# Reordering the end of the space stage and reading index and gate in place

## What was changed

The diff moves four things. At the end of the space stage the vector engine's order is changed: the rounding of the tile counts comes first, then the last residual sum and norm, interwoven with the choice for the pair before, and the plan and the choice of the last pair come ahead of the first weight copies. ScalarE copies the first expert weights ahead of the last margin, and six filler products on TensorE (twelve matmuls in the trace) are gone. In the expert stage index and gate are read from the input buffer; the copy of them is gone, and the load into a buffer waits for the scaled result (`s.y`) of the tile that was in it, where it waited for the copy (`s.where`). The digits of the first group are loaded into registers once per stage and engine.

```diff
+    def early_tiles(self, dve):
+        self.rounded(dve, 0.5 / P - 0.5)
...
     def early_plan(self, dve):
         v, m = self.nc.vector, self.m
-        self.rounded(dve, 0.5 / P - 0.5)
...
                 r.vector_slots(dve, n.step(-2))
+                r.early_tiles(dve)
                 r.early_plan(dve)
...
-    where = [sb(f"where{j}", ROW - D) for j in range(GROUP)]
...
+    first_owners = {}
...
             row = plan_value(sp, t, ROWS - P)
-            wait(sp, s.where, t + NTILE * turn - GROUP + 1)
+            wait(sp, s.y, t + NTILE * turn - GROUP + 1)
             sp.dma_start(x_in[j][:], rows_in[bass.ds(row, P), :]).then_inc(loaded[j], 16)
...
-        owner = experts_of(dve, 0)
+        owner = first_owners["dve"] = experts_of(dve, 0)
...
-        def destinations(t, j):
-            wait(dve, s.x_t_ps, t + 1)
-            nc.vector.tensor_copy(where[j][:], x_in[j][:, D:]).then_inc(s.where, 1)
-
         def result(t, q, j, owner):
             wait(dve, stored[j], q * 16 + of_slot(j, turn))
             wait(dve, s.y_ps, t + 1)
             nc.vector.tensor_tensor(y_raw[j][:], y_ps[j % 2][:, 0:D], m.b2[:, bass.ds(owner * D, D)], ALU.add).then_inc(s.y_raw, 1)
-            nc.vector.tensor_copy(to[j][:], where[j][:, 0:1])
+            nc.vector.tensor_copy(to[j][:], x_in[j][:, D:D + 1])
             wait(dve, s.y_raw, t + 1)
-            nc.vector.tensor_scalar(y[j][:], y_raw[j][:], where[j][:, 1:2], None, ALU.mult).then_inc(s.y, 1)
+            nc.vector.tensor_scalar(y[j][:], y_raw[j][:], x_in[j][:, D + 1:D + 2], None, ALU.mult).then_inc(s.y, 1)
...
-            owner = experts_of(dve, q)
+            owner = first_owners["dve"] if is_tile(q, 0, 0) else experts_of(dve, q)
...
-                if not ends(q, j + 2):
-                    destinations(t + 2, (j + 2) % GROUP)
...
-        owner = experts_of(act, 0)
+        owner = first_owners["act"]
...
         r.tensor_ranks(pe, LAST2.step(-1))
-        keep_busy(pe, m, m.bank[4], 6)
         r.tensor_transposed(pe, LAST2)
...
-        r.vector_logits(dve, LAST2.step(-1))
-        r.vector_marks(dve, LAST2.step(-1))
+        before = LAST2.step(-1)
+        r.early_tiles(dve)
         end(LAST2)
         r.norm_stats(dve, LAST2, s.x3)
-        r.vector_gates(dve, LAST2.step(-1))
+        r.add_bias(dve, before)
         r.norm_moments(dve, LAST2)
+        r.find_tops(dve, before)
+        r.subtract_tops(dve, before)
         r.norm_ends(dve, LAST2)
-        r.vector_place(dve, LAST2.step(-1))
+        r.find_indices(dve, before)
+        r.pick(dve, before)
+        r.mark(dve, before)
+        r.mark_both(dve, before)
+        r.vector_gates(dve, before)
+        r.vector_place(dve, before)
         r.early_plan(dve)
+        r.vector_choose(dve, LAST2)
         first_weights(dve, LAST2)
-        r.vector_choose(dve, LAST2)
         r.vector_place(dve, LAST2)
...
         r.scalar_normed(act, LAST2)
-        r.scalar(act, LAST2)
+        r.scalar_transposed(act, LAST2)
         first_weights(act, LAST2)
+        r.scalar_margin(act, LAST2)
```

More of the change, by code:

```diff
@@ L1578, in experts @@
         semaphores(ctx, nc, prefix, "x_t_ps x_t w1 h_ps h_act h_dve y_ps y")
-    s.where, s.w2 = semaphores(ctx, nc, prefix, "where w2")
+    (s.w2,) = semaphores(ctx, nc, prefix, "w2")
     begun = sb("begun", 1)
@@ L1795, in vector @@
             nc.vector.memset(begun[:], 0.0).then_inc(s.begun, 1)
-        owner = experts_of(dve, 0)
+        owner = first_owners["dve"]
         for t in range(2):
-            destinations(t + NTILE * turn, t)
             hidden(t + NTILE * turn, t, owner[t])
@@ L1807, in scalar_first @@
         r.early_planned(act, last)
-        owner = experts_of(act, 0)
+        owner = first_owners["act"] = experts_of(act, 0)
         for t in range(3):
@@ L1831, in group @@
         def group(q):
-            owner = experts_of(act, q)
+            owner = first_owners["act"] if is_tile(q, 0, 0) else experts_of(act, q)
             for j in range(GROUP):
```

## The computation

```
x = x + attn_a(layernorm(x))     # 4 heads, 64 slots, a recurrence over 1024 steps
x = x + ffn(layernorm(x))
x = x + attn_b(layernorm(x))     # complex diagonal state, 64 wide: "space"
x = x + ffn(layernorm(x))

def ffn(x):                      # 8 experts, 128 -> 512 -> 128, top 2
    logits = x @ router_w + router_b
    scores, idx = top_k(logits, 2)
    gates = softmax(scores)
    for each expert e:
        h = relu(x @ W1[e] + b1[e])
        out += (h @ W2[e] + b2[e]) * (gate of e, or 0)
```

## Baseline

| what | value |
| --- | --- |
| median of 3 runs | 477.13 us (476.63 to 481.77) |
| the profiled execution | 474.91 us, its span 473.1 us |
| PE (TensorE) busy | 395.2 us, 84% |
| DVE (VectorE) busy | 358.0 us, 76% |
| ACT (ScalarE) busy | 247.2 us, 52% |
| chain that ended last, by engine | PE 63%, DVE 17%, ACT 6%, issue 6%, DMA 5% |
| mean granted TensorE clock | 0.915 of full |

### One profiled run, no edit

The page is one execution under the profiler, slowest core; times in us unless marked ns, Lnnn a source line. Parts: engine busy times, 40 slices in busy tenths (PEclk is TensorE's granted clock), DMA queues, the critical chain, the costliest instruction groups (busy, mean ns, idle before and its releaser), DMA issues.

```text
span 473.1 us, 12730 instructions
## 1 busy us (share of the span) xinstructions
PE 395.2 (84%) x3453; PEld 341.0 (72%) x3453; DVE 358.0 (76%) x1552; ACT 247.2 (52%) x696; POOL 181.2 (38%) x235
## 2 busy tenths in 40 slices
PE   0499899999999997797999999578778789999930
PEld 0286677878778785696999998466656679999930
DVE  4447878888888886768988982789887589898834
ACT  1547284654737452444677750565542355777710
POOL 4799500303203032425454541005456334544530
PEclk9979999999999997789999999976775799999985
DMA  7990000000000000113332213201011213222218
GB/s 169 272 231 2 1 0 3 25 1 25 13 13 24 3 24 13 51 51 87 81 81 67 67 50 107 84 1 42 29 40 43 70 54 86 80 68 72 61 56 240
DMA packets 41059, 29.41 MB, mean 62 GB/s; under 512 B 5936, under 2 KB 37456, under 8 KB 41008
## 3 DMA queue, kind: packets, MB, share of 16 engines
q1 hardware_dynamic: 31488, 17.19, 14.7%
q0 software_dynamic: 4544, 9.38, 6.0%
q10 hardware_dynamic: 4976, 2.23, 1.7%
HBM read 16.23 MB, written 12.55 MB: 61 GB/s over the span
## 4 chain that ended last, share of the span: by engine, by line
PE 63%; DVE 17%; ACT 6%; issue 6%; DMA 5%; DVEq 2%; ACTq 1%; POOLq 0%
PE banks L1693 13%; PE banks L1683 13%; PE banks L1056 3%; PE banks L972 3%; PE banks L1048 2%; DMA results<-expert_results 2%; PE banks L439 2%; PE banks L1089 2%; PE banks L1079 2%; PE banks L990 2%; PE banks L1099 2%; PE banks L1008 2%; PE banks L1040 2%; PE banks L997 2%; DMA x_rows<-in_L_attn_a_x_dram 2%
## 5 line engine op out<-in xcount | busy, mean ns | idle before, releaser
L761 POOL DMA_INDIRECT expert_inputs<-ro_rows,ro_slots x64 | 62.7, 980 | 179.3 <-DVE ro_slots L755 164.4
L1659 POOL DMA_INDIRECT expert_results<-ex_y,ex_to x78 | 75.3, 965 | 85.9 <-DVE ex_y L1754 77.1
L1693 PE MATMUL banks<-ex_w_of_tile,ex_h 128*128 128x128 f32 x624 | 85.6, 281 | 8.8 <-DVE ex_h L1739 8.8
L1683 PE MATMUL banks<-ex_x_t,ex_w_of_tile 128*128 128x128 f32 x624 | 86.5, 284 | 2.0 <-ACT ex_x_t L1819 2.0
L1693 PEld LDWEIGHTS banks<-ex_w_of_tile,ex_h 128*128 128x128 f32 x624 | 77.5, 195 | 11.7 <-DVE ex_w_of_tile L1722 8.6
L1683 PEld LDWEIGHTS banks<-ex_x_t,ex_w_of_tile 128*128 128x128 f32 x624 | 79.3, 199 | 3.0 <-ACT ex_x_t L1819 3.0
L1739 DVE TENSOR_SCALAR ex_h<-banks,b 128x128 f32<-128x128 f32 x156 | 46.9, 340 | 5.6 <-PE banks L1683 5.3
L1827 ACT ACTIVATE ex_h<-banks,b 128x128 f32<-128x128 f32 x156 | 48.3, 360 | 3.8 <-PE banks L1683 3.8
L1819 ACT COPY ex_x_t<-banks 128x128 f32<-128x128 f32 x78 | 20.7, 265 | 54.4 <-PE banks L1675 54.4
L1804 ACT COPY ex_w_of_tile<-w 128x512 f32 x78 | 47.9, 618 | 2.3 <-issue 1.8
L1722 DVE COPY ex_w_of_tile<-w 128x512 f32 x78 | 35.7, 459 | 4.7 <-issue 1.0
(11 more groups left out here) (269 smaller groups left out, 836.3 us busy)
## 6 DMA issues: line engine op xcount, KB each, us to landing
ex_x_in<-expert_inputs SPq DMA_DIRECT2D x78, 65.0 KB
w<-in_L_ffn_W_dram SPq DMA_DIRECT2D x1, 2048.0 KB, 9.2
w<-in_L_ffn_W_dram SPq DMA_DIRECT2D x8, 256.0 KB, 7.1
results<-expert_results SPq DMA_DIRECT2D x6, 256.0 KB, 4.8
expert_results<-ex_y,ex_to POOLq DMA_INDIRECT x78
expert_inputs<-zero_rows SPq DMA_DIRECT2D x2, 520.0 KB, 9.6
expert_inputs<-zero_rows SPq DMA_DIRECT2D x16, 65.0 KB
expert_inputs<-ro_rows,ro_slots POOLq DMA_INDIRECT x64, 2.4
```

Of the source, the lines that this page charges most:

```text
L761: self.nc.gpsimd.indirect_dma_start(rows_out[:, :], bass.IndirectOffsetOnAxis(ap=self.slots[n.k % SETS][:, 2 * u + k:2 * u + k + 1], axis= ...
L1659: nc.gpsimd.indirect_dma_start(rows_out[:, :], bass.IndirectOffsetOnAxis(ap=to[j][:], axis=0), y[j][:], None).then_inc(stored[j], 16)
L1683: mm = pe.matmul(h_ps[j % 2][f // 2][:, P * (f % 2):P * (f % 2) + P], w1[j % GROUP][:, P * f:P * f + P], x_t[j % 2][:], start=True, stop=True)
L1693: mm = pe.matmul(y_ps[j % 2][:, 0:D], h[j % 2][:, f, :], w2[j][:, D * f:D * f + D], start=(f == 0), stop=(f == FB - 1))
```

## Measured

The kernel now needs 3.4% more time.

The changed kernel takes 494.92 us (median of 4 runs, 489.95 to 498.28) against 477.56 us before; the ratio is 1.0345, 95% interval 1.0291 to 1.0399: slower by 17 us. The profiled execution took 493.34 us, its span is 491.5 us.

A forecast was written before the change was run, and what follows sets the result against it. The prediction took TensorE to set the steady tile at 1.89 us, with the later load making the circle too long. Gains of -4 us and a loss of +8 us gave +4 us: 481 us, range 472 to 489.

The forecast's parts named there:

- gain of 4 us: Space-stage end and first expert tiles: some 2.5 us from the new order, about 1.5 us from digits and no index copy.
- loss of about 8 us: Expert loop: loads waiting for the scaled result cost 0.1 to 0.2 us a tile over about 68 tiles, +7 to +13.
- The circle: Expert loop: from result through load and transpose to the result two tiles later, 0.2 us too long, more with semaphores.
- The number of tiles: Both expert stages: about 68 steady tiles, each charged an estimated 0.1 to 0.2 us, +7 to +13 us.
- 2.5 us: Space-stage end: filled idle time, dropped fillers and earlier weights give 1.1 us on the plan, about 1.5 before the first product.
- The other 1.5 us: First tiles of both expert stages: digits loaded once and no index copy on the vector engine give about 1.5 us.
- The clock in the loop: Expert loop: TensorE's clock was assumed to stay full; no time was charged for it.
- The strongest other side: Expert loop: the load lands just in time, 0.2 us being within result shifts; only gains remain, 472.5 us.

## Afterwards

### Why the prediction was wrong

It forecast 481 us, 4 us more, as the sum of a gain of 4 us and a loss of about 8 us; measured were 17 us more (ratio 1.0345). It had the cause of the loss right and two terms of the sum wrong: it charged 0.1 to 0.2 us to every tile, where 18 tiles lost 0.54 us each and the other 46 lost 0.22; and it counted on 4 us of gain, of which no run shows more than 1 us, and that not told from zero.

**What made the kernel slower.** The load of a tile's rows now waits until the tile that was in the buffer has been scaled, with four buffers. With that wait alone put into the old kernel it took 496.60 us against 476.01; with the early copy of index and gate and its early release put back into the new kernel, all else kept, it took 476.38 against the same 476.01. That is the main cause, and both runs show it.

**The circle (right in kind, too small).** The prediction followed one buffer from result through load and transpose to the result two tiles later, and found it 0.2 us too long, more with the semaphores; it made 0.1 to 0.2 us a tile of it. The circle measures 4.37 us in one turn, where PE alone needs 3.79 for two tiles: 0.58 us too long there, and 0.22 us a tile, 0.44 for two, over the steady stretches. The terms that were mis-sized are, in that turn: issue to landing 1.87 us, where the bytes' movement gave 1.67; 0.12 us from landing to the transpose, which was put at nothing; and the products. From the start of the transpose to the end of the eight result products are 1.39 us in the changed kernel, where PE has waited, and 1.17 in the old one, whose flowing trace the prediction took over:

```profile
401.83 0.27 PE L1675 MATMUL banks<-const,ex_x_in 128*128 128x128 f32 x1
...
401.94 1.06 PE L1693 MATMUL banks<-ex_w_of_tile,ex_h 128*128 128x128 f32 x8
```

From the scaled result to the issue of the load it was 0.16 us, less than the 0.24 that were charged.

The Trainium skill, page "DMA: Bandwidth & Descriptors", section "Anatomy of one DMA — SWDGE (gpsimd) path", says of a transfer that GpSimd issues that it has a fixed cost of about 2.0 us, most of which passes until the last byte is confirmed at its target. By its fit the 66,560 bytes of a tile would take an estimated 2.15 us. The load here is issued by SyncE, and the trace of the changed kernel has 1.8 us for it (median, 1.7 to 3.4). In the trace of the kernel before, the load issued at 401.43 moves its bytes from about 402.4 to 403.1: here some 1.0 us pass ahead of the bytes.

**The number of tiles (wrong).** The prediction charged all 68 tiles beyond the first ones at one rate. The 46 steady tiles lost 10.0 us, which by itself is within its 7 to 13. The 18 tiles around the end of the early plan (from the 8th to the 16th tile of the first expert stage and from the 6th to the 16th of the second) lost 9.8 us more, 0.54 us each. There SyncE also stores zero rows, and it needs 1.1 to 1.2 us for each issue with its register loads. The old kernel's SyncE timeline has the rhythm:

```profile
396.89 0.34 SPq L1628 DMA_DIRECT2D ex_x_in<-expert_inputs  x1
398.00 0.36 SPq L879 DMA_DIRECT2D expert_inputs<-zero_rows  x1
399.21 0.34 SPq L1628 DMA_DIRECT2D ex_x_in<-expert_inputs  x1
400.31 0.35 SPq L879 DMA_DIRECT2D expert_inputs<-zero_rows  x1
```

The next load follows at 401.43. Load and store together take 2.2 to 2.3 us where a tile takes 1.9. Here is a misreading too: the prediction tied the load at 401.43 to the small copy that ended 0.24 us before it. That load had been free to go since the copy of the tile before, which ended at 399.31, and it came when SyncE's turn came. The copy that ended 0.24 us before it belongs to the next load, which went out only at 405.46, after SyncE had waited 1.5 us for zero rows to land; its tile was transposed at 407.52, with no idle time of PE before it. So in this stretch the old kernel already used up its lead without losing time, which left little room for a later release. After the stretch, the first load of the loop waits for the zero rows to land. In the changed kernel's chain that is:

```profile
416.53 1.94 DMA expert_inputs<-zero_rows
...
419.58 1.74 DMA ex_x_in<-expert_inputs
```

One load in that stretch (issued at 413.15) was met by its transpose only at 416.71, and PE had stood idle 1.60 us. With a load that waits for the scaled result of one tile less, the steady tiles lost nothing and the whole kernel still took 482.66 us against 476.01. In its trace these two stretches had grown by 1.5 and 4.9 us: they need more lead than a steady tile. How the 9.8 us divide between SyncE's rate, the wait for the zero rows and slower landings stays open: storing the zero rows ahead of the loads left the time at 1.0399 of the kernel before, with the late load alone it was 1.0416, and giving the stores to GpSimd made it worse, 1.0536, as the last of them then came later still.

**The gain of 4 us (not there).** 2.5 us were forecast from the end of the space stage: 1.1 us on the plan and 1.5 more before the first product. With the reorder alone the kernel took 474.94 us against 476.01, -1.0 us and not told from zero (ratio 0.9936 to 1.0022). In the traces the plan came 0.6 us earlier, counted from the cast of the slots of the sixth pair. The same cast for the seventh pair comes 5.40 us after it in the kernel before and in the changed one: VectorE, having filled the idle time ahead of the logits, now waits for the ranks just before the place of the seventh pair:

```profile
369.31 0.18 DVE L730 TENSOR_TENSOR ro_place<-banks,next_slot 128x16 f32<-128x16 f32 x1 [0.65 <-PE banks L624]
```

The first scaled result of the second expert stage came 2.0 us earlier with the reorder alone, and 1.5 us of that went again at the load that waits for the last zero rows, which took 3.56 us to land there. It came only 0.7 us earlier in the changed kernel (21.22 against 21.93 us from the same cast). There the first transpose waited for its load, 2.69 us from issue to landing, and PE began the hidden layer at half clock:

```profile
374.77 2.69 DMA ex_x_in<-expert_inputs
...
378.34 2.09 PE banks L1686 x8
```

Windows of the changed kernel hold a granted clock of 0.50 (the 1.2 GHz level) from 366 to 386 us, while before the change the window from 366 to 370 us, which answers to some 375 to 379 us here, had 1.00, and the first eight hidden products took 1.27 us. Without the six fillers the clock didn't rise there; but the reorder alone, also without them, had 0.79 in its window from 366 to 370 us, 11 to 15 us after the same cast, so the fillers don't explain it by themselves.

The other 1.5 us, from digits loaded once and no index copy, are not seen: with the copy back and the digits loaded once, the first five steps of the second stage took 14.38 us instead of 14.49; without the copy the first seven of the first stage took 20.46 us instead of 20.74. In the kernel with the copy back the steady tiles of the second stage took 44.66 us instead of 43.70, which ate part of what the space end had given; no run tells why.

**The clock in the loop (right).** It was assumed to stay full, and in the changed kernel's windows from 440 to 460 us it does, with a PE busy share of 0.97.

**The strongest other side (wrong).** It said that 0.2 us is within what ends of results can shift, and that the load may land just in time, at 472.5 us. It didn't; the shortfall was 0.44 us for two tiles on average, about twice as large.

### What to carry to other kernels

When a buffer's last reader moves, find the circle that closes over it (release, issue, landing, first use, and what the in-order engine puts between that use and the next release) and compare its length with the pace of the engine that sets the tile. Take each term from a place where the engine has waited, since products that start from a stop take longer than in a full pipeline (1.39 against 1.17 us here). A copy of 0.16 us can buy two tiles of lead for the load behind it, and a queue that shares its time with other issues needs more lead than the steady loop shows.

### What the runs showed of the hardware that was not expected

- A load or store on SyncE with its address from a register comes 1.1 to 1.2 us after the one before at the earliest in these rows, though the issue itself is shown with 0.34 us.
- An idle gap of 1.90 us on PE, with the load waiting for one tile less, was followed by 3.6 us at a granted clock of 0.53, and one of 2.24 us, with the zero rows stored by GpSimd, by 3.6 us at 0.56. One of 1.60 us in the changed kernel and one of 1.77 us in the old kernel with the late load left it at 1.00, as did the regular gaps of some 0.3 us.
- Landings of the same 65 KB load lie between 1.7 and 3.4 us, median 1.8. The last 65 KB store of zero rows landed after 1.94 us in the changed kernel, after 2.36 and 3.56 us in two others.
